# Three buffers for the feed-forward activation, a B ring of three pairs, spread loads and later products in a Mamba and feed-forward kernel

## The diff under test

Four things change, all in the second part.

1. hh gets a third buffer. It lies in row 6 of bb; the scratch row that ScalarE's copy for a third of the sums uses (ev_third) moves to row 7. Copy, subtraction and store take buffer k % 3, and the counts that wait for all stores are adapted (h_stores).
2. The B ring has three pairs. load_bb for a pair is issued at position 2p - 7 and waits for injection 2p - 5, in place of 2p - 9 and 2p - 7.
3. SP issues the four loads of the next step's u and dt at n = 2, 3, 4 and 5, one each.
4. GpSimd makes u times dt at n = 9, 12, 13 and 14.

```diff
+B_PAIRS = 3
+DU_AT = (9, 12, 13, 14)
...
+            h_third = bb[:, 2 * B_PAIRS, :].bitcast(F16).rearrange("p (a t) -> p a t", t=T)
+            h_parts = (hh[:, 0, :, :], hh[:, 1, :, :], h_third)
...
-            ev_third, _ = region(work, yc_at + H, (T,))
+            ev_third = bb[:, 2 * B_PAIRS + 1, :]
...
+            def h_stores(b, n):
+
+                return len(range(b, n, 3))
+
...
-                        ring = slice(pair % 4 * 2, pair % 4 * 2 + 2)
+                        ring = slice(pair % B_PAIRS * 2, pair % B_PAIRS * 2 + 2)
...
-                        for b in range(2):
-                            sp.wait_ge(s_hs[b], LEAD + 16 * (LAST_I * C // 2 + ci + 1))
+                        for b in range(3):
+                            sp.wait_ge(s_hs[b], LEAD + 16 * h_stores(b, LAST_I * C + 2 * ci + 2))
...
-                            pair = (s + 9) // 2
+                            pair = (s + 7) // 2
                             if pair < STEPS * N // 2:
-                                sp.wait_ge(s_inj, LEAD + 2 * pair - 6)
+                                sp.wait_ge(s_inj, LEAD + 2 * pair - 4)
                                 load_bb(pair)
...
-                            sp.dma_start(h_s[i * C + p], hh[:, (k - 3) % 2, :, :]).then_inc(s_hs[(k - 3) % 2], 16)
+                            sp.dma_start(h_s[i * C + p], h_parts[(k - 3) % 3]).then_inc(s_hs[(k - 3) % 3], 16)
...
-                        if n == 2 and step + 1 < STEPS:
+                        if 2 <= n < 6 and step + 1 < STEPS:
                             nc_, ng = divmod(step + 1, G)
                             b = (step + 1) % 2
-                            atleast(sp, s_inj, N * step)
-                            atleast(sp, s_dec, N * J * step)
-                            for half in range(2):
-                                js = slice(half * 2, half * 2 + 2)
+                            half = n % 2
+                            js = slice(half * 2, half * 2 + 2)
+                            if n == 2:
+                                atleast(sp, s_inj, N * step)
+                            if n < 4:
                                 src = du_s[ng, :, js, :] if nc_ == 0 else u_s[ng, nc_, :, js, :]
                                 sp.dma_start(dub[:, b, js, :], src).then_inc(s_du[b], 16)
-                            for half in range(2):
-                                js = slice(half * 2, half * 2 + 2)
+                            if n == 4:
+                                atleast(sp, s_dec, N * J * step)
+                            if n >= 4:
                                 sp.dma_start(dtb[:, b, js, :], dt_s[ng, nc_, :, js, :]).then_inc(s_dt[b], 16)
...
-                        atleast(act, s_hs[k % 2], k // 2 * 16)
-                        act.activation(hh[:, k % 2, 0, :], hb[:, :], ACT.Copy).then_inc(s_hi, 1)
+                        atleast(act, s_hs[k % 3], k // 3 * 16)
+                        act.activation(h_parts[k % 3][:, 0, :], hb[:, :], ACT.Copy).then_inc(s_hi, 1)
...
-                            if 8 <= n < 8 + J and G <= step + 1 < STEPS:
-                                b, j = (step + 1) % 2, n - 8
+                            if n in DU_AT and G <= step + 1 < STEPS:
+                                b, j = (step + 1) % 2, DU_AT.index(n)
```

More of the change, by code:

```diff
@@ L170, in mixer_kernel @@
         s_dt, s_du = ([sem(f"s_{a}{b}") for b in range(2)] for a in ("dt", "du"))
-        s_bb = [sem(f"s_bb{b}") for b in range(4)]
+        s_bb = [sem(f"s_bb{b}") for b in range(B_PAIRS)]
         z_st = [sem(f"z_st{b}") for b in range(2)]
@@ L410, in _ @@
                             sp.wait_ge(f_lo, LEAD + DT)
-                            for pair in range(4):
+                            for pair in range(B_PAIRS):
                                 sp.dma_start(bb[:, 2 * pair:2 * pair + 2, :], bt_s[2 * pair:2 * pair + 2, 0:T].partition_broadcast(P)
@@ L1047, in mixer_kernel @@
              ).split())
-            s_ug, s_ys, s_wq, s_bt, s_hs = ([sem(f"s_{a}{b}") for b in range(2)] for a in "ug ys wq bt hs".split())
+            s_ug, s_ys, s_wq, s_bt = ([sem(f"s_{a}{b}") for b in range(2)] for a in "ug ys wq bt".split())
+            s_hs = [sem(f"s_hs{b}") for b in range(3)]
             c_in, q_cv, c_st = (sem(a) for a in "c_in q_cv c_st".split())
@@ L1150, in load_bb @@
                         c = pair // 8 // G
-                        ring = slice(pair % 4 * 2, pair % 4 * 2 + 2)
+                        ring = slice(pair % B_PAIRS * 2, pair % B_PAIRS * 2 + 2)
                         sp.dma_start(bb[:, ring, :], bt_s[n, c * T:(c + 1) * T].partition_broadcast(P)
-                                     ).then_inc(s_bb[pair % 4], 16)
+                                     ).then_inc(s_bb[pair % B_PAIRS], 16)
                     def load_gate(half, dst):
@@ L1294, in _ @@
                         if k == UNITS + 2:
-                            for b in range(2):
-                                sp.wait_ge(s_hs[b], LEAD + 16 * UNITS // 2)
+                            for b in range(3):
+                                sp.wait_ge(s_hs[b], LEAD + 16 * h_stores(b, UNITS))
                             sp.wait_ge(s_lu, LEAD + UNITS)
@@ L1685, in _ @@
                             if e % 2 == 0:
-                                pool.wait_ge(s_bb[pair % 4], LEAD + pair // 4 * 16 + 16)
+                                pool.wait_ge(s_bb[pair % B_PAIRS], LEAD + pair // B_PAIRS * 16 + 16)
                             pool.tensor_tensor(inj[:, e % RING, :, :], dub[:, step % 2, :, :],
-                                               bb[:, e % 8:e % 8 + 1, :].broadcast_to([P, J, T]), ALU.mult
+                                               bb[:, e % (2 * B_PAIRS):e % (2 * B_PAIRS) + 1, :].broadcast_to([P, J, T]),
+                                               ALU.mult
                                                ).then_inc(s_inj, 1)
-                            if 8 <= n < 8 + J and G <= step + 1 < STEPS:
-                                b, j = (step + 1) % 2, n - 8
+                            if n in DU_AT and G <= step + 1 < STEPS:
+                                b, j = (step + 1) % 2, DU_AT.index(n)
                                 pool.wait_ge(s_du[b], LEAD + (step + 1) // 2 * 32 + 32)
@@ L1703, in _ @@
                             pool.wait_ge(s_hi, LEAD + k + 1)
-                            pool.tensor_tensor(hh[:, k % 2, 1, :], hb[:, :], hh[:, k % 2, 0, :], ALU.subtract
+                            pool.tensor_tensor(h_parts[k % 3][:, 1, :], hb[:, :], h_parts[k % 3][:, 0, :], ALU.subtract
                                                ).then_inc(s_lo, 1)
```

4 lines of the change are left out of this document (2 added, 2 removed).

## The computation

```python
x = L0_attn_hidden_states
xn = _layernorm(x, axis=-1)
s = _L0_attn_ref(xn, ...)          # selective state-space branch
g = _silu(_L0_ffn_ref(xn, ...))    # quantised feed-forward with low-rank parts
return x + s * g
```

```python
dA = jnp.exp(dt_t[..., None] * A)
state = state * dA + (dt_t * u_t)[..., None] * B_t[:, None, :]
y = jnp.einsum('bdn,n->bd', state, C_t)      # shapes shortened
```

## The kernel as it stood

| | us |
|---|---|
| three runs | 2757.62, 2753.00, 2755.85 |
| median | 2755.85 |
| span of the profiled execution | 2757.4 |
| busy PE, DVE, ACT, POOL | 2653.1, 2392.3, 1587.5, 1999.2 |

### One profiled run, no edit

How to read it: one execution, slowest core, us unless ns; L and a number is a source line. 1 busy time by engine, 2 the same in 40 slices (tenths; PEclk the granted TensorE clock), 3 DMA queues, 4 the chain that set the end, 5 groups by cost and what they waited for, 6 DMA issues and landing times.

```text
span 2757.4 us, 41660 instructions
## 1 busy us (share of the span) xinstructions
PE 2653.1 (96%) x14980; PEld 1529.7 (55%) x14980; DVE 2392.3 (87%) x2900; ACT 1587.5 (58%) x2657; POOL 1999.2 (73%) x957
## 2 busy tenths in 40 slices
PE   6999999799999999999999999989999998999999
PEld 3545555355555555555555555556666665655644
DVE  5978877699999998888888888899999999999920
ACT  4444645666666666777777776655555555445500
POOL 2302223188999998888898988888999898999811
PEclk9999999899999999999999999999999999999999
DMA  7755476255565545454445445564565658666541
GB/s 246 239 173 193 141 268 210 100 161 177 157 194 172 161 135 160 130 156 138 150 124 166 130 126 161 169 198 120 156 157 133 165 128 254 163 175 192 149 128 58
DMA packets 338798, 449.10 MB, mean 163 GB/s; under 512 B 170592, under 2 KB 181088, under 8 KB 334496
## 3 DMA queue, kind: packets, MB, share of 16 engines
q1 hardware_dynamic: 338592, 446.43, 54.1%
HBM read 312.39 MB, written 133.96 MB: 162 GB/s over the span
## 4 chain that ended last, share of the span: by engine, by line
PE 34%; DVE 28%; issue 10%; DMA 3%; POOL 3%; ACT 1%; SPq 0%; DVEq 0%; POOLq 0%; ACTq 0%
DVE inj L1543 15%; DVE ysum L1563 9%; PE main_bank L1781 6%; PE main_bank L1783 6%; PE xtp_turned L1739 6%; PE main_bank L1857 4%; PE misc_bank L1781 3%; PE misc_bank L1783 3%; DMA h_s<-work 3%; PE misc_bank L1857 2%; POOL inj L1687 2%; DVE work L1597 1%; DMA gs_s<-work 1%; PE main_bank L1792 1%; DVE us L1572 1%
## 5 line engine op out<-in xcount | busy, mean ns | idle before, releaser
L1687 POOL TENSOR_TENSOR inj<-dd,bb 128x2048 f32<-128x2048 f32 x255 | 1156.4, 4535 | 181.0 <-PE xtp_turned L1739 179.7
L1739 PE MATMUL xtp_turned<-ident,inj 128*128 128x128 f32 x4096 | 626.3, 276 | 41.8 <-DVE inj L1543 31.1
L1543 DVE TENSOR_TENSOR_SCAN inj<-ssm_decay,carry,inj 128x512 f32<-128x512 f32 x512 | 655.8, 1281 | 4.1 <-ACT ssm_decay L1393 3.6
L1543 DVE TENSOR_TENSOR_SCAN inj<-main_decay,carry,inj 128x512 f32<-128x512 f32 x512 | 652.8, 1275 | 0.5 <-ACT main_decay L1393 0.3
L1739 PEld LDWEIGHTS xtp_turned<-ident,inj 128*128 128x128 f32 x4096 | 504.5, 142 | 253.0 <-DVE inj L1543 79.1
L1563 DVE SCALAR_TENSOR_TENSOR ysum<-xtp_turned,cT,ysum 128x512 f32<-128x512 f32 x707 | 522.6, 739 | 97.8 <-PE xtp_turned L1739 97.1
L1393 ACT ACTIVATE main_decay<-dd,aneg 128x512 f32<-128x512 f32 x511 | 351.1, 687 | 369.9 <-DVE inj L1543 369.5
L1393 ACT ACTIVATE ssm_decay<-dd,aneg 128x512 f32<-128x512 f32 x511 | 352.4, 690 | 282.7 <-DVE inj L1543 281.1
L1781 PE MATMUL main_bank<-xx,work 128*128 128x512 f16 x936 | 355.1, 379 | 2.4 <-ACT work L1406 2.4
L1783 PE MATMUL main_bank<-xx,work 128*128 128x512 f16 x936 | 355.2, 380 | 0.0
L1699 POOL TENSOR_TENSOR ysum<-ysum,work 128x512 f32<-128x512 f32 x239 | 306.2, 1281 | 10.5 <-ACT work L1439 10.5
(11 more groups left out here) (208 smaller groups left out, 3956.1 us busy)
## 6 DMA issues: line engine op xcount, KB each, us to landing
bb<-bt_s SPq DMA_DIRECT2D x128, 512.0 KB, 5.9
work<-w_s SPq DMA_DIRECT2D x48, 512.0 KB, 3.8
work<-in_gu_q SPq DMA_DIRECT2D x88, 256.0 KB, 3.4
h_s<-work SPq DMA_DIRECT2D x88, 256.0 KB, 3.8
u_s<-inj SPq DMA_DIRECT2D x64, 256.0 KB, 4.4
dd<-dt_s SPq DMA_DIRECT2D x32, 512.0 KB, 8.8
gs_s<-work SPq DMA_DIRECT2D x64, 256.0 KB, 6.1
us<-u_s SPq DMA_DIRECT2D x60, 256.0 KB, 5.4
```

Of the source, the lines that this page charges most:

```text
L1543: v.tensor_tensor_scan(inj[:, s % RING, j, :], decay[j % 2][:, :], inj[:, s % RING, j, :], carry[:, step % G * J + j, n:n + 1], ALU.mult, ...
L1687: pool.tensor_tensor(inj[:, e % RING, :, :], dub[:, step % 2, :, :], bb[:, e % 8:e % 8 + 1, :].broadcast_to([P, J, T]), ALU.mult).then_inc ...
L1739: mm = pe.transpose(turned[t % 2][:, j * P:(j + 1) * P], inj[:, s % RING, j, t * P:(t + 1) * P], ident[:, :])
```

## Forecast, written ahead of the run

VectorE bounds the gate stretch, TensorE the feed-forward, GpSimd the end; late stores stall TensorE. Terms -14.9 - 0.5 - 0.8 + 0.5 = -15.7 take 2757.62 to 2741.9, or 2740.1 from the median; forecast 2741, range 2735 to 2751.

## Timing with the edit

The edit saved 0.51% of the run time.

| | before | after |
|---|---|---|
| median, runs on the same chip | 2756.73 us (2753.0 to 2758.47, 4 runs) | 2742.55 us (2741.62 to 2743.2, 4 runs) |
| ratio, 95% interval | | 0.9949 (0.9937 to 0.9961) |
| span of the profiled execution | 2757.4 | 2741.1 |
| busy PE, DVE, ACT, POOL | 2653.1, 2392.3, 1587.5, 1999.2 | 2650.1, 2393.4, 1584.7, 1999.0 |

The kernel is 14.2 us faster by the medians; 2741 was forecast. No engine does less work: busy times are the same to 3 us. Idle time has gone.

The account below looks back on a forecast made before the run.

Parts of the forecast that it names:

- Stores, -14.9: Feed-forward stretch, slots 64 to 147: the third activation buffer removes all 33 waits for stores; -14.9 us.
- Spreading inside that term: Feed-forward stretch: spreading the next step's loads brings stores sooner; alone half of 14.9 us, already counted with the third buffer.
- Step-size load with 4.2 us to spare: Last step-size load, issued at n = 5, wanted by GpSimd behind the injection of n = 9: costs nothing.
- Transition, +0.5 (0 to +4): Step 9, from slot 148: later step-size loads delay SP's loads of d_b and scale; +0.5 us, bounds 0 and +4.
- Gate stretch, -0.5: Gate stretch, step 3: later products end VectorE's 0.52 us of idling before 984.61; -0.5 us.
- Output stretch, -0.8: Step 14: with products moved, 2.8 us lost becomes a loss of 2.0; -0.8 us, bounds -2.8 and +2.
- B ring, 0: B rows in three pairs: less time to land, no cost; 0 us, bounds 0 and 0.5 a case.
- 0.2 us lie between: Whole kernel: the profiled span, 2757.4 us, is 0.2 us below the highest of three times, 2757.62.
- Stores only the messenger: Feed-forward stretch: GpSimd's subtraction still holds ScalarE, so only 0.5 and 1.7 us go; 2754 us, chance 0.08.
- Handed back: Slots 148 to 155 take the upper bound, +4 us, and step 14 its +2; 2747 us, chance 0.18.
- Slower: Late step-size load misses n = 9 and GpSimd stands; 12 steps lose 2.4 us each, 2770 us, chance 0.04.
- The terms are small by the other sign: Output stretch and transition both gain, by 2 and 3 us; 2736 us, chance 0.04.

Follow-up runs that it names:

- the third pattern of places: Products of u and step size at n = 9, 11, 13, 15, against the kernel with u's loads at n = 2, step size's at n = 3: 2741.37 us.

## Afterwards

### Why the prediction was right

**Stores, -14.9.** Right in mechanism and size. Slots 64 to 147 gave 14.5 (787.18 - 772.71) in the change and in the kernel with the third buffer alone. The 0.4 short of the clean rate, 772.3, lie in slot 142 of every kernel here; I did not follow them further. Of the 14.5 us, 11.2 are idle time of the array (11.4 before, 0.2 after). The clock was 1.00 in all of 1600 to 1700, so the 1.7 us of clock belonged to the stall: the dip to 0.57 went when the stall did. That leaves 1.6 us that I can't place. The reading by the earlier trace rows, a clean piece of the same stretch as the yardstick, was what made the term exact. The 43.0 us of ScalarE's waits would have said three times too much.

**Spreading inside that term.** "Alone I would give this part half of the 14.9" was wrong in both ways: 11.5 in the stretch, and nothing in all, because the products stayed at n = 8. The prediction had looked only at how the stores fare, and at the load's slack after both parts. The order of the two parts matters: the later products are what the spreading needs.

**Step-size load with 4.2 us to spare.** The step that failed, though it cost little. The spare time was read in step 3 (15.0 us less 0.4), and 10.4 us was the slowest landing of loads that all went out at n = 2, at step 9 ahead of the transition's own loads. In the change step 9 has 11.7 us from issue to the moment the data is wanted, and 13.8 us to land. The wait was 2.21 us, once, and 1.6 us in the second execution. It is one of the signs that the prediction had named for being wrong. The prediction had named this step's burst for ScalarE and did not ask about GpSimd in it.

**Transition, +0.5 (0 to +4).** The profiled executions of the change gave -1.6 and -0.2 against before (98.11 and 99.53 against 99.71). The stretch scatters as much between executions of one program: two loads a slot took 97.12 and 99.81, and everything but the third buffer, with the loads spread, 96.57. So neither a price of the spreading nor the 2.7 us that the third buffer alone seems to take off (97.03) can be told from single profiles. What sorts them is the granted clock of the stretch: 0.95 in the four profiles of 96.57 to 97.18 us, 0.93 in those of 97.45 and 98.11, 0.91 in the five of 99.53 to 99.98, leaving out the load at n = 7 and spreading alone (106.46). Kernels of two and of three buffers are on either side, and so is one program, two loads a slot, in its two executions:

```profile
1803.61:1900.73 97.12, 85.19 (x568) 55.28 (x567) 90.65 (x100) 50.64 (x91) 85.69 (x39) 0.95 0.62 172
```

```profile
1802.45:1902.26 99.81, 87.87 (x568) 56.65 (x567) 90.86 (x100) 50.62 (x91) 85.70 (x39) 0.91 0.60 167
```

What moves the clock there is open. The 1.6 us that the change gained in this stretch were not forecast; they helped the span of 16.3 us less by luck. The waits can be told: "it just fits" was right to about a microsecond, with no wait for the scale in one execution and 1.26 us in the other.

**Gate stretch, -0.5.** -0.65 to -0.7, in the change and with the products alone; VectorE's wait of slot 58 is gone. Slots 0 to 47 give 0.7 back. VectorE has two new waits there for stores of gs_s, of 0.32 and 0.27 us (slots 6 and 10), and slot 38 is 0.4 longer without one. This was not predicted.

**Output stretch, -0.8.** -0.86, by the mechanism predicted: the 2.8 us at slots 232 to 235 are gone (2462.70 - 2434.14 = 28.56) and 1.9 appear at slots 236 to 239 (30.47 for 28.55). The queue model of GpSimd, added up from single durations, gave 2.0. For the third pattern of places the same argument gave less loss, and was wrong; so it was right here in size and not shown in cause.

**B ring, 0.** 0: no wait for a B row, ratio 0.9995 (0.9985 to 1.0004).

**The time around the span.** "0.2 us lie between" was a misreading. The profiled execution of after is 2742.86 us with a span of 2741.1, and every execution with both on record has 1.7 to 1.9 us around its span. The execution of the earlier trace rows was thus one of about 2759.2 us and none of the three timed ones. From 2759.2 the sum gives 2743.5, and the profiled execution of after took 2742.86; with the misreading it gave 2741.9. The median fell less, 14.2 us, since the execution profiled before lay 2.5 us above its median and the one after 0.3.

**Rivals.** "Stores only the messenger" is excluded by the stretch and by line 1805's vanished wait. "Handed back": its wait for the scale shows once, with 1.26 us and not 4, and the output stretch kept the loss of 1.9 to 2.0 that the forecast already had. "Slower" did not happen, but the kernel with the load at n = 7 shows its mechanism. There the waits are longer than the one priced at 2.4 us a step, and nearly all of each counts where the price let 2 us go free. "The terms are small by the other sign" did not come: the output stretch gained 0.86 us, as forecast, and the transition 1.6 and 0.2.

### What to carry to other kernels

When a copy waits for a store of the buffer's last user, one more buffer can remove the stall without touching what delays the store, as it did here for all of 33 waits; calming the DMA traffic removed a part of it and moved the risk to whoever needs the calmed load. Size the gain by the rate of a piece of the same stretch without stalls, not by adding up waits. Before a load is issued later, take its slack in the worst step, with the landing times of that step's burst: 14.6 us of time in a quiet step and 10.4 to land before the change were 11.7 and 13.8 in the busy step after it.

### What the runs showed of the hardware that was not expected

- A store of 256 KB that lands in 3.8 us by the median took 13.6 at the transition, and the 512 KB load of the step size 13.8 for a median of 7.6. Both were issued within 0.6 us of each other in one burst (322 GB/s over 10 us).
- A wait of GpSimd at one place of a step is passed on nearly whole: 125.0 us of waits stand beside 119.6 us of time (with a lower clock, 0.973 for 0.990), and one wait of 9.0 us made its slot 8.3 longer, although GpSimd idles over 100 us before injections elsewhere in the feed-forward stretch.
- The same program at the same slot had the array's clock at 1.00 in one execution and at 0.52 in another over 3 us, for 1.5 us of time in that slot (6.94 and 8.43).
- Runs of the kernel before scatter over 10 us (2753.51 to 2763.51, 46 runs in three comparisons), those of the change over 3 (2741.45 to 2744.39, nine runs). The stores' stalls can be a part of it: slots 64 to 147 take 784.13 to 787.18 us in the three kernels that have them in full, and 772.70 to 772.72 in the seven profiles with three buffers and no load at n = 7. They are not all of it. Two loads a slot, without them, took 2736.07 to 2742.88 in six runs, and the first scan of slot 0, ahead of every edit in the slots, came between 546.73 and 550.06 us in the 13 profiles.
